# Routing of the late batches spread over the slots, and combining over three rounds, in a graph convolution and mixture-of-experts kernel

## The diff under test

In the last graph steps, ScalarE makes the four odd masks of the last batch, each as a square and a relu, and GpSimd goes from one scatter to the next. The choice and the ranks of batch 5 leave step 8 and join those of batches 6 and 7 in `routing`, which now lies between the slots of four rounds instead of three; batches 5 and 6 are placed at slots 17 and 21 (before at 9 and 10), batch 7 at slot 26 (before at 17). The first three weight copies are made in step 8, for which ScalarE waits there for the whole `pack`. The residual x1 is no longer rebuilt from its mean and deviation; it is stored to DRAM (`keep_x1`, also ahead of the load of `pack`) and loaded again (`x1_load`). The combining of a quad is spread over three rounds with two sets of buffers, and all four of its normalizations are ScalarE's. Expert numbers are read into registers once for two rounds.

```diff
-        EARLY = 3
+        EARLY = 4
...
+            def keep_x1(b):
+
+                sp.wait_ge(dve_h, pair_no(1, b + 1, PAIRS - 1) + 1)
+                sp.dma_start(x1_d[:, b * T:(b + 1) * T, :], x1b[:]).then_inc(x1_kept, 16)
+
+            def x1_load(c):
+
+                wait(sp, dve_out, c - 1)
+                if c < 2:
+                    sp.wait_ge(x1_kept, 16 * NB)
+                sp.dma_start(uc[c % 2], x1_d[:, c * QT:(c + 1) * QT, :]).then_inc(x1_in[c % 2], 16)
...
+                if b > 2:
+                    keep_x1(b - 3)
...
+            keep_x1(NB - 3)
             keep(NB - 3)
             sp.wait_ge(pe_ag, pair_no(1, NB - 1, PAIRS))
             sp.wait_ge(dve_mask, NB * PAIRS)
-            sp.wait_ge(pool_mask, NB * PAIRS - FIRST)
+            sp.wait_ge(act_mask, PAIRS)
+            keep_x1(NB - 2)
             sp.dma_start(pack[:, :, 0:F], w1_d.rearrange("e h f -> h e f")).then_inc(pack_in, 16)
             w2_v = w2_d.rearrange("e (c p) h -> c p e h", p=P)
             for c in range(FH):
                 sp.dma_start(pack[:, :, W2C + c * H:W2C + (c + 1) * H], w2_v[c]).then_inc(pack_in, 16)
             sp.dma_start(pack[:, :, B2C:B2C + H], b2_d.partition_broadcast(P)).then_inc(pack_in, 16)
-            keep(NB - 2)
...
-                    out_store(o - C0, u)
+                    out_store(o - C0 - 2, u)
+                    x1_load(o - C0)
...
-                for p in range(FIRST if b == 0 else 0, PAIRS):
-                    mask_odd(b, p, b % 2)
-                    if b == NB - 1:
-                        scatter(0, range(6 + p, 7 + p))
-            scatter(0, range(6 + PAIRS, KSEL * T))
+                if b < NB - 1:
+                    for p in range(FIRST if b == 0 else 0, PAIRS):
+                        mask_odd(b, p, b % 2)
+            scatter(0, range(6, KSEL * T))
...
+                if s == 4:
+                    ranks(NB - 3, NPLACED)
...
+                if s == 6:
+                    pe.wait_ge(act_yT, NB * 2 - 2)
+                    gate(NB - 2)
+                if s == 7:
...
+            def mask_square(b, p, parity):
+
+                act.wait_ge(adj_in[p % 2], b * 32 + (p // 2 + 1) * 16)
+                act.wait_ge(pe_ag, pair_no(1, b - 1, p) + 1)
+                nc.scalar.activation(mask[parity][:, 2 * p + 1, :, :], adj_st[:, p % 2, :, P:2 * P], ACT.Square,
+                                     bias=neg1[:, 0:1]).then_inc(act_sq, 1)
+
+            def mask_relu(p, parity):
+
+                act.wait_ge(act_sq, p + 1)
+                m = mask[parity][:, 2 * p + 1, :, :]
+                nc.scalar.activation(m, m.bitcast(f32), ACT.Relu, scale=-1.0, bias=one[:, 0:1]).then_inc(act_mask, 1)
...
+                    if at == NB - 1 and p == 0:
+                        mask_square(i, 3, i % 2)
+                        mask_relu(3, i % 2)
...
+                    if p == 2 and not conv1:
+                        act.wait_ge(pack_in, 16 * (2 + FH))
+                        nc.scalar.activation(pack[:, :, B1C:B1C + FH], b1c[:], ACT.Copy).then_inc(act_pack, 1)
...
+                    if at == NB - 2 and p > 0:
+                        mask_square(i + 1, p - 1, 1 - i % 2)
+                        mask_relu(p - 1, 1 - i % 2)
...
+            GATED = {0: (0,), 1: (1,), 2: (2, 3), 3: (4, 5), 4: (6, 7)}
+            NORMED = {5: (0,), 6: (1,), 7: (2, 3)}
...
-                    if quad is not None and r == 0:
-                        gated(*quad)
-                    if quad is not None and r == 3:
-                        combine(quad[0])
-                    if quad is not None and r == 6:
-                        combine_norm(quad[0])
+                    if o >= C0 and r in GATED:
+                        gated(o - C0, GATED[r])
+                    if o > C0 and r == 1:
+                        combine_rstd(o - C0 - 1)
+                    if o > C0 and r in NORMED:
+                        combine_norm(o - C0 - 1, NORMED[r])
...
+            def first_copies():
+
+                dve.wait_ge(dve_tiles, 1)
+                ex = experts_of(0, EPAD + AHEAD)
+                dve.wait_ge(act_pack, 1)
+                for r in range(AHEAD):
+                    copy_weights(r, r, ex[EPAD + r])
...
-                if at > 2:
+                if 2 < at < NB:
...
+                    if not conv1:
+                        first_copies()
                     elu2(i, PAIRS - 1)
                     stats2(i, PAIRS - 1)
+                if at == NB - 2:
+                    make_mask(i + 1, 2, 1 - parity)
...
+                for n, b in enumerate((NB - 3, NB - 2, NB - 1)):
+                    if s == 9 * n:
+                        choose_values(b)
+                    if s == 9 * n + 1:
+                        choose_indices(b)
+                    if s == 9 * n + 2:
+                        choose_onehot(b)
+                    if s == 9 * n + 5:
+                        take_ranks(b)
                 if s == 16:
+                    place_counts(NPLACED)
+                if s == 17:
+                    place(B0[NPLACED])
+                if s == 21:
+                    place(B0[NPLACED] + 1)
+                if s == 22:
+                    place_tiles(NPLACED)
...
+                if s == 25:
                     place_counts(NG - 1)
-                if s in range(17, 17 + GROUPS[NG - 1]):
-                    place(B0[NG - 1] + s - 17)
-                if s == 17 + GROUPS[NG - 1]:
+                if s == 26:
+                    place(NB - 1)
+                if s == 27:
...
+            def add_outputs(c):
+
+                dve.wait_ge(act_gated, c + 1)
+                y, y2 = yc[c % 2], gath[c % 4].rearrange("p (t k) d -> p t k d", k=KSEL)
+                link(V.tensor_tensor(y, xhat2[:, c * QT:(c + 1) * QT, :], y2[:, :, 0, :], ALU.add))
+                me.wait()
+                V.tensor_tensor(y, y, y2[:, :, 1, :], ALU.add).then_inc(dve_gath, 1)
...
+            def add_beta(c):
+
+                dve.wait_ge(x1_in[c % 2], (c // 2 + 1) * 16)
+                link(V.tensor_tensor(uc[c % 2], uc[c % 2], beta[:].unsqueeze(1).broadcast_to([P, QT, H]), ALU.add))
+
+            def times_gamma(c):
+
+                dve.wait_ge(act_nc, c + 1)
+                link(V.tensor_tensor(yc[c % 2], yc[c % 2], gamma[:].unsqueeze(1).broadcast_to([P, QT, H]), ALU.mult))
+
+            def add_residual(c):
+
+                me.wait()
+                wait(dve, o_out[c % 2], c // 2 * 16)
+                V.tensor_tensor(oc[:, c % 2, :, :], yc[c % 2], uc[c % 2], ALU.add).then_inc(dve_out, 1)
+
+            def combine(c, r):
+
+                if c > 1 and r == 1:
+                    times_gamma(c - 2)
+                if c > 1 and r == 2:
+                    add_residual(c - 2)
+                if c > 0 and r == 0:
+                    combine_var(c - 1)
+                if c > 0 and r == 3:
+                    combine_rstd(c - 1)
+                if c > 0 and r == 4:
+                    add_beta(c - 1)
+                if r == 6:
+                    add_outputs(c)
+                if r == 7:
+                    combine_stats(c)
...
+            combine_var(CT - 1)
+            times_gamma(CT - 2)
+            add_residual(CT - 2)
+            combine_rstd(CT - 1)
+            add_beta(CT - 1)
+            times_gamma(CT - 1)
+            add_residual(CT - 1)
             for c in range(CT, CQ):
-                for part in range(OCT):
-                    combine(c, c % 2, part)
+                add_outputs(c)
+                combine_stats(c)
+                combine_var(c)
+                add_beta(c)
+                combine_rstd(c)
+                times_gamma(c)
+                add_residual(c)
```

More of the change, by code:

```diff
@@ L51, in gnn_moe_kernel @@
     adj_v = adj_d.rearrange("b (i p) j -> b p i j", p=P)
+    x1_d = nc.dram_tensor("residual", (P, NT, H), f32).ap()
     SLOTS = [n * OCT * P for n in NO]
@@ L206, in gnn_moe_kernel @@
         xh2_kept = sem("xh2_kept")
+        x1_kept = sem("x1_kept")
+        x1_in = [sem(f"x1_in{u}") for u in range(2)]
         pe_gate, dve_m1, pe_rank, dve_rank = sem("pe_gate"), sem("dve_m1"), sem("pe_rank"), sem("dve_rank")
@@ L279, in adj_load @@
                     wait(sp, dve_first, p - 1)
-                wait(sp, pool_mask, b * PAIRS + p - 1 - FIRST)
+                wait(sp, pool_mask, min(b * PAIRS + p - 1, (NB - 1) * PAIRS) - FIRST)
+                if b == NB - 1:
+                    wait(sp, act_mask, p - 1)
                 src = adj_v[bass.ds(b, 1), :, :, p * PW:(p + 1) * PW]
@@ L376, in _ @@
             arrived(0)
-            for q in range(3):
+            for q in range(2):
                 xs_load(q, 0, q % 2)
+            keep(NB - 2)
+            xs_load(2, 0, 0)
             keep(NB - 1)
+            keep_x1(NB - 1)
             for g in range(NG):
@@ L386, in _ @@
                 for u in range(2):
-                    oct_io(end + u, g, u if end >= C0 else None, following=(g + u, g + 1))
-            for c in range(CT, CQ):
```

(109 more changed lines are left out.)

132 lines of the change are left out of this document (35 added, 97 removed).

## The computation

```python
# graph part; punct_graph and aug_adj are the same adjacency, so the first mask is empty
masks = stack([(adj == 1) & (adj != 1), adj == 1])
deg = maximum(masks.sum(axis=2), 1.0)[..., None]
def conv(x, w_rel, w_root, b):
    out = einsum('bnd,de->bne', x, w_root) + b
    for r in range(2):
        agg = einsum('bij,bid->bjd', masks[r], x) / deg[r]
        out = out + einsum('bjd,de->bje', agg, w_rel[r])
    return out
h = elu(conv(layernorm(x), w_rel1, w_root1, b1)); h = elu(conv(h, w_rel2, w_root2, b2))
x = x + h
# expert part on z = layernorm(x): 16 experts, two for each node
topk_vals, topk_idx = top_k(z @ gate_w + gate_b, 2)
w = softmax(topk_vals)
expert_out = relu(z @ w1[e] + b1[e]) @ w2[e] + b2[e]        # e: the two chosen
y = z + sum(w * expert_out)
out = x + (layernorm(y) * gamma + beta)
```

## Baseline

| | before |
|---|---|
| median of three runs (lowest to highest) | 586.14 us (584.68 to 588.22) |
| the profiled execution: its time, its span | 586.87 us, 585.1 us |
| busy: PE, VectorE (DVE), ScalarE (ACT), GpSimd (POOL) | 80%, 76%, 59%, 64% |
| mean granted TensorE clock | 0.92 |
| scatters by GpSimd, L441 | 128, mean 0.99 us each, with 0.30 us between |
| gathers by GpSimd, L451 | 128, mean 1.03 us each, with 0.30 us between |
| a mask by GpSimd, L418, odd and even batches | 2.86 and 3.02 us |
| GpSimd in the chain of waits | 4%, nearly all of it gathers in the last 60 us |

### Profiler output for the unedited kernel

How to read it: one execution, slowest core, us unless ns; L and a number is a source line. 1 busy time by engine, 2 the same in 40 slices (tenths; PEclk the granted TensorE clock), 3 DMA queues, 4 the chain that set the end, 5 groups by cost and what they waited for, 6 DMA issues and landing times.

```text
span 585.1 us, 13201 instructions
## 1 busy us (share of the span) xinstructions
PE 468.1 (80%) x3793; PEld 447.1 (76%) x3793; DVE 442.6 (76%) x1818; ACT 344.9 (59%) x990; POOL 377.3 (64%) x358
## 2 busy tenths in 40 slices
PE   2668989999999978998849589999998999898000
PEld 2658989999998977887848589999987888887000
DVE  4575796999998998978757664555698988899564
ACT  3132445464536324444445267777899999999543
POOL 2465554554645465777777777777777777477770
PEclk9798999999999987997959899999999999999555
DMA  8898786868686784118736256666666666664321
GB/s 197 255 321 271 268 268 236 266 240 266 217 272 214 249 283 154 60 71 264 251 103 179 89 160 183 176 196 178 180 174 186 167 182 170 171 183 122 104 66 42
DMA packets 124117, 111.66 MB, mean 191 GB/s; under 512 B 8048, under 2 KB 110736, under 8 KB 123920
## 3 DMA queue, kind: packets, MB, share of 16 engines
q1 hardware_dynamic: 114112, 93.34, 51.2%
q0 software_dynamic: 8192, 16.79, 10.1%
q10 hardware_dynamic: 1744, 0.69, 0.9%
HBM read 65.18 MB, written 37.75 MB: 176 GB/s over the span
## 4 chain that ended last, share of the span: by engine, by line
PE 30%; DVE 24%; ACT 20%; DMA 10%; issue 9%; POOL 4%; SPq 1%; DVEq 1%; POOLq 0%; ACTq 0%
PE AG L676 8%; DMA adj_st<-in_adj 8%; PE AG L508 8%; ACT hid L908 7%; PE AG L693 5%; POOL gath L451 4%; ACT gath L881 4%; DVE vv L1039 4%; DVE st L982 3%; PE TR L662 2%; ACT xn L755 2%; DVE sm L1030 2%; ACT xsT L873 2%; DVE topi L1098 2%; PE AG L510 2%
## 5 line engine op out<-in xcount | busy, mean ns | idle before, releaser
L451 POOL DMA_INDIRECT gath<-expert_outputs,pos x128 | 132.1, 1032 | 44.3 <-issue 44.0
L441 POOL DMA_INDIRECT expert_inputs<-xhat,pos x128 | 126.2, 986 | 41.1 <-issue 37.9
L676 PE MATMUL AG<-pack,hid 128*128 x768 | 123.5, 284 | 13.1 <-DVE ysb L1322 6.6
L676 PEld LDWEIGHTS AG<-pack,hid 128*128 128x128 f32 x768 | 102.1, 193 | 22.0 <-issue 21.8
L508 PE MATMUL AG<-zp,mask_even 128*128 128x258 f32 (+1 forms) x512 | 80.8, 302 | 14.3 <-DVE vv L1039 8.9
L508 PE MATMUL AG<-zp,mask_odd 128*128 128x258 f32 (+1 forms) x512 | 81.1, 303 | 6.6 <-DVE vv L1039 5.2
L508 PEld LDWEIGHTS AG<-zp,mask_even 128*128 128x128 f32 x512 | 68.9, 200 | 16.5 <-issue 15.1
L1322 DVE TENSOR_TENSOR ysb<-AG,pack 128x128 f32<-128x128 f32 x192 | 54.5, 284 | 34.8 <-PE AG L676 34.2
L793 ACT ACTIVATE ee<-vv,neg 128x256 f32<-128x256 f32 x64 | 32.6, 509 | 80.7 <-DVE vv L1039 79.8
L908 ACT ACTIVATE hid<-AG,wc 128x128 f32<-128x128 f32 x216 | 66.6, 370 | 20.0 <-PE AG L693 19.7
L508 PEld LDWEIGHTS AG<-zp,mask_odd 128*128 128x128 f32 x512 | 69.2, 200 | 8.6 <-issue 5.8
(11 more groups left out here) (147 smaller groups left out, 967.8 us busy)
## 6 DMA issues: line engine op xcount, KB each, us to landing
adj_st<-in_adj SPq DMA_DIRECT2D x32, 1024.0 KB, 6.5
expert_inputs<-zero SPq DMA_DIRECT2D x48, 256.0 KB, 8.1
xs<-expert_inputs SPq DMA_DIRECT2D x48, 256.0 KB
expert_outputs<-ysb SPq DMA_DIRECT2D x48, 256.0 KB
xhat<-in_x SPq DMA_DIRECT2D x8, 512.0 KB, 8.1
xhat<-xn SPq DMA_DIRECT2D x8, 512.0 KB, 3.4
out<-h SPq DMA_DIRECT2D x16, 256.0 KB, 2.3
xb<-xhat SPq DMA_DIRECT2D x7, 512.0 KB, 3.5
```

The costliest lines, as they stand in the source:

```text
L441: pool.indirect_dma_start(xs_d[g][:, :], bass.IndirectOffsetOnAxis(ap=pos[:, b, k, t:t + 1], axis=0), xhat2[:, b * T + t, :], None).then_i ...
L451: pool.indirect_dma_start(gath[c % 4][:, t * KSEL + k, :], None, y_d[g][:, :], bass.IndirectOffsetOnAxis(ap=pos[:, n // T, k, n % T:n % T ...
L676: m = nc.tensor.matmul(YB[r % 2][:, 0:H], hid[:, r % 4, half, :], pack[:, bass.ds(e, 1), W2C + half * H:W2C + (half + 1) * H] .rearrange(" ...
```

## Forecast, written ahead of the run

The prediction took the end to hang on GpSimd's gathers of group 2, with the slots just ahead: 496 us plus 78.4 us gives 574.4 us, plus 0.5 us for two more norms makes 575 us, range 567 to 583.

## Timing with the edit

Run time went up by 0.63%.

The changed kernel takes 590.37 us (median of 20 runs, 586.29 to 594.64) against 587.07 us before on the same chip (20 runs): a ratio of 1.0063, with a 95% interval of 1.0042 to 1.0084. It is slower by 0.6%. Its profiled execution has a span of 589.2 us, 4.1 us more than the one of before.

The account below looks back on a forecast made before the run.

Parts of the forecast that it names:

- the load of the expert weights ... now waits for the residual's store, give about half back: Ahead of the first slot: ScalarE's masks and the later load return about half of some 5 us saved in step 8.
- The strongest way to slower: Weights wait inside step 8 and x1's extra 8 MB delay slots and batch 5 by over 12 us: near 590 us.
- Work leaves step 8: Step 8: removing choices and ranks and copying weights there saves some 5 us.
- ScalarE's masks cost time in steps 6 and 7: Graph part: ScalarE's masks, together with the load of expert weights, give back about half of some 5 us.
- Early slots of 1.5 us with thinner pieces: Slots up to batch 5's placement at slot 17: about 1.8 us each falls to 1.5 us, reaching slot 17 near 324 us.
- Rounds 8 to 11 run as before, at 8 us: Slot rounds 8 to 11, before combining: unchanged by the change, at 8 us.
- Combining rounds fall from 10.1 to about 9.5 us: Combining rounds, bound by ScalarE: two activations fewer a round take them from near 10.1 to about 9.5 us.
- GpSimd scatters batches 0 to 4 by 314 us and then waits for batch 5: GpSimd, scattering from 218.4 us: through near 314 us, then waits until slot 17 near 324 us, losing most saved mask time.
- The end hangs on GpSimd's gathers of group 2, from 496 us on: GpSimd: 48 scatters after batch 5's placement to 385 us, then 80 gathers of 111 us, ending near 496 us.
- both chains must move: From slot 0 on: GpSimd and the slots run side by side, and both must get earlier for the end to move.
- group 2 is stored by 494 us, just ahead of GpSimd: Slots chain: group 2's results should be stored by 494 us, just ahead of GpSimd's 496 us.
- 78.4 us from that gather to the end, and 0.5 us for two more norms in the tail: After group 2's first gather: 48 gathers and the last quad take 78.4 us, plus 0.5 us for two ScalarE norms.

Follow-up runs that it names:

- both edits: Changed kernel with the expert-weights wait and first three weight copies behind step 8, and batch 6's residual stored by ScalarE: 582.19 us, ratio 0.9916.

## Review

### Why the prediction was wrong

The forecast was 575 us, in a range of 567 to 583, and faster with a chance of 0.86; 590.37 us came out, slower by 0.6%. The main cause is the wait for the expert weights that the change put inside step 8, the last step of the graph part, ahead of the first slot. It holds ScalarE for 8.77 us, and with it VectorE, TensorE and the first slot. With that wait and the copies that hang on it moved behind step 8, and all else of the change kept, the kernel took 581.33 us, 0.9% faster than before and 1.5% faster than the changed kernel by the ratios; the first slot came 29.3 instead of 36.0 us after the end of step 7.

- *"the load of the expert weights ... now waits for the residual's store, give about half back", with a first slot near 298 us.* This is the step that failed. Removing work from step 8 was put at 5 us and the loss by masks and load at about half of it, a gain of some 2.5 us ahead of the first slot (which gives 299 us and not 298); what came was a loss of 4.4 us, 36.0 against 31.6 us from the end of step 7 to the first slot. The load did start late, at 271.39 instead of 266.46 us, and it needs some 23 us until ScalarE is released, to 294.59 us. ScalarE reached the wait at 285.8 us. The first slot came at 305.77 us, 7.8 us behind the forecast. The strongest way to slower that the prediction named had this wait, and 590 us, with a chance of 0.08. That its number came out is in part luck: it had slots and the placement of batch 5 delayed by over 12 us, while the first slot came 7.8 us behind the forecast and 4.1 us later than before, and the placement, 15.2 us later than before, cost nothing. The residual's extra 8 MB, which it blamed too, were not tried by themselves. The prediction had no price for the load itself; its start, its length and the place of the wait in step 8, held against each other, give the 8.8 us. With the residual's store given to ScalarE, so that the load no longer stood behind it, the wait was 2.03 us and the kernel took 584.05 us.
- *Work leaves step 8.* Right: with the wait away, the stretch from the end of step 7 to the first slot is 29.3 us against 31.6 before. That is 2.3 us, not 5, and with the three copies moved out too.
- *ScalarE's masks cost time in steps 6 and 7.* They didn't show: step 7 ended at 269.8 us, at 270.0 before.
- *Early slots of 1.5 us with thinner pieces.* Mis-sized: batch 5 was placed, at slot 17, 28.6 us after the first slot, 1.7 us each, and the first 32 slots took 55.4 us against 53.6 before. Most of that difference is the clock: behind two stops of 1.04 and 1.09 us the granted clock was 0.50 for 3 us and 14 matmuls fitted in, and with the wait moved behind step 8 and the same pieces between the slots it was 1.00 there, 28 fitted in, and the 32 slots took 53.8 us, which is still 1.7 us each. With the routing alone put back, those slots took 53.0 us, but the kernel was still at 588.11 us, and GpSimd, which got batch 5 11.9 us earlier, waited 10.67 us for group 0's results.
- *"Rounds 8 to 11 run as before, at 8 us."* Wrong: rounds 8 to 11 took 33.3 instead of 32.3 us, and rounds 4 to 11 together 66.8 instead of 64.6 us, 8.35 us each. The prediction had nothing on the expert numbers, now read for two rounds at once; with numbers read each round, these rounds took 64.2 us and the kernel 584.79 us.
- *Combining rounds fall from 10.1 to about 9.5 us.* Right: rounds 12 to 19 went from 82.1 to 76.7 us, that is 10.3 to 9.6 us each. By 20 us windows ScalarE did about 35 instructions a round before and 32 after (68 and 67 in a window). No run undid the combining alone.
- *GpSimd scatters batches 0 to 4 by 314 us and then waits for batch 5; most of the saved mask time turns into this wait.* Right: it was through at 314.6 us and then waited 20.68 us. Batch 5 came at 335.3 us, not at 324, as the slots were late.
- *The end hangs on GpSimd's gathers of group 2, from 496 us on; both chains must move, and group 2 is stored by 494 us, just ahead of GpSimd.* That both must move was right, which of them comes last was wrong. GpSimd was free at 502.45 us and waited 7.16 us; the slots decided, at 509.6 us. Already before the change GpSimd had waited 5.63 us there. The last of group 2's stores was issued at 504.64 us, 10.6 us behind the forecast 494: 7.8 us of that lay ahead of the first slot and 2.9 us in the slots. The gather then came 5.0 us behind that store (4.9 before), for which the forecast had 2 us. Its terms for the slots don't add up to its 494 either: 298 us, 32 slots of 1.5, eight rounds of 8 (if rounds 4 to 7 take 8 too) and eight of 9.5 make 486.
- *78.4 us from that gather to the end, and 0.5 us for two more norms in the tail.* It took 79.6 us. The last 48 gathers took 64.0 us from the first to the start of the last, 63.3 before. In the tail VectorE's last wait for ScalarE's norms grew from 0.31 to 1.71 us, 0.8 us of it on the chain that ended last (1.68 against 0.91 us from the first norm to the gamma product).

So the change had a real gain, 5.4 us of combining, and paid for it with 4.4 us ahead of the slots, 1.8 us in the early ones, 2.2 us in rounds 4 to 11, where the expert numbers are read for two rounds, and 1.2 us at the end.

### What to carry to other kernels

Before a wait for a long load is moved forward into an engine's queue, take the load's start (with every wait that stands ahead of it in its issuer's queue) and its duration, and check that it lands before the engine gets there: here a store ahead of the load let it start 4.9 us later and the forward wait cost 8.8 us, to save three copies of 0.3 us each. Idle time that a change gives an engine is worth nothing until the chain beside it moves too; GpSimd's masks became a wait of 20.7 us. Where a loop is full on one engine, batching small work of another (here the reading of 16 or 21 numbers instead of 8 or 13) can open a gap that the lead of the loop doesn't cover: 2.6 us in eight rounds here.

### What the runs showed of the hardware that was not expected

An idle stretch of TensorE amid the early slots costs more than its length. In the changed kernel it waited 2.97 us for VectorE's ranks, and the matmuls behind ran at half clock:

```profile
346.56 0.19 PE L570 MATMUL GP<-carry,onesb 128*128 128x16 bf16 x1 [2.97 <-DVE carry L1188]
...
347.65 1.06 PE L712 MATMUL AG<-pack,hid 128*128 x4
...
350.06 0.61 PE L712 MATMUL AG<-pack,hid 128*128 x4
```

Windows of the same kernel, granted clock in the third number from the end:

```profile
347.00:350.00 3.00, 3.00 (x16) 3.00 (x16) 1.37 (x10) 1.03 (x3) 2.25 (x3) 0.52 0.17 52
350.00:353.00 3.00, 3.00 (x27) 2.85 (x27) 2.53 (x10) 2.12 (x8) 2.39 (x3) 1.00 0.81 236
```

At 0.52 (1.2 GHz) 16 matmuls fit into 3 us, at 1.00 (2.4 GHz) 27 did. The Trainium skill names the two levels, 1.2 GHz after idling and 2.4 GHz under sustained work, in TensorE: Matmul & The Clock Gate, section What's actually happening; the trace agrees. The kernel before had such a stretch too, behind a wait of 3.61 us at 327.64 us, so this one is a cost of routing between slots in either form and not the cause of the difference.

The length of a stop doesn't decide alone. Behind the same two stops of 1.04 and 1.09 us, 22 to 24 us after the first slot, 3 us passed at 0.50 (14 matmuls) in the changed kernel and at 0.56 (16) with the residual's store moved to ScalarE, but at 1.00 (28 in each) with the wait moved behind step 8 and with both edits. The first 32 slots took 55.4 and 55.2 us in the first two, 53.8 and 53.7 us in the others. One trace was taken of each, and which stop is followed by the half clock isn't shown.
